# Attention sum of a graph network: f32 steps become two products of split rows, table stored in units of two banks

**Trace summary.** The page is one execution under the profiler, slowest core; times in us unless marked ns, Lnnn a source line. Parts: engine busy times, 40 slices in busy tenths (PEclk is TensorE's granted clock), DMA queues, the critical chain, the costliest instruction groups (busy, mean ns, idle before and its releaser), DMA issues.

```text
span 6558.0 us, 77567 instructions
## 1 busy us (share of the span) xinstructions
PE 5181.5 (79%) x19175; PEld 3636.4 (55%) x19176; DVE 3946.1 (60%) x9442; ACT 1591.9 (24%) x3091; POOL 3601.9 (55%) x3549
## 2 busy tenths in 40 slices
PE   5999996999998777777666666539999997766766
PEld 4777775777776433434344444318887785333333
DVE  4444446666665666666666666686666665555555
ACT  2444443444444000000122222213333331000000
POOL 0000005777775777777677777613333334777776
PEclk8999998999999777777788888859999998677666
DMA  5888986666665444444677777636776674444443
GB/s 212 342 342 342 346 342 206 217 215 218 215 214 190 124 123 124 124 124 124 198 243 244 242 243 242 188 101 229 244 238 236 233 238 162 117 116 116 117 117 111
DMA packets 483436, 1330.95 MB, mean 203 GB/s; under 512 B 138722, under 2 KB 263500, under 8 KB 413317
## 3 DMA queue, kind: packets, MB, share of 16 engines
q1 hardware_dynamic: 322613, 883.66, 37.8%
q0 software_dynamic: 160464, 443.17, 23.7%
HBM read 688.06 MB, written 638.42 MB: 202 GB/s over the span
## 4 chain that ended last, share of the span: by engine, by line
PE 63%; DVE 12%; issue 10%; POOL 6%; DMA 5%; ACT 2%; SPq 2%; DVEq 1%; POOLq 0%; ACTq 0%
PE ps L1405 26%; PE ps L1580 10%; PE ps L1429 8%; PE ps L1384 6%; PE ps L1563 5%; PE ps L1369 4%; POOL ring L634 3%; DMA work<-place_dram 2%; POOL A L634 2%; DVE W L819 2%; DVE A L819 2%; ACT ring_r L1190 1%; SPq L480 1%; DVE A_r L766 1%; DVEq L785 1%
## 5 line engine op out<-in xcount | busy, mean ns | idle before, releaser
L622 POOL DMA_INDIRECT ring<-table,idx x2490 | 2365.8, 950 | 1836.5 <-DVEq L843 974.0
L1405 PE MATMUL ps<-ring,W 128*128 128x256 f32 x3320 | 1197.3, 479 | 429.6 <-DVE W L819 256.6
L1405 PEld LDWEIGHTS ps<-ring,W 128*128 128x128 f32 x3320 | 686.2, 230 | 863.1 <-issue 418.3
L819 DVE TENSOR_SCALAR W<-iota,dloc,norm 128x128 f32<-128x128 f32 x1660 | 597.4, 361 | 768.9 <-PE ps L1405 760.8
L1405 PE MATMUL ps<-ring,A 128*128 128x256 f32 x1660 | 732.6, 549 | 260.3 <-DVE A L819 197.8
L647 POOL TENSOR_TENSOR ring<-ring,work 128x1024 f32<-128x1024 f32 x208 | 409.6, 1970 | 802.6 <-DMA ring<-rows_dram 802.4
L1580 PE MATMUL ps<-W_r,work_r 128*128 128x512 f32 x1960 | 701.7, 441 | 0.0
L837 DVE TENSOR_TENSOR X<-X,ps 128x256 f32 x1660 | 687.7, 414 | 16.0 <-PE ps L1405 14.0
L1405 PEld LDWEIGHTS ps<-ring,A 128*128 128x128 f32 x1660 | 347.1, 252 | 610.3 <-DVE A L819 340.7
L1384 PE MATMUL ps<-ring_r,work_r 128*128 128x512 f32 x1568 | 541.0, 398 | 72.3 <-DVE A_r L766 50.2
L1429 PE MATMUL ps<-W_r,work_r 128*128 128x512 f32 x1568 | 558.3, 439 | 0.0
(11 more groups left out here) (239 smaller groups left out, 7393.4 us busy)
## 6 DMA issues: line engine op xcount, KB each, us to landing
table<-A SPq DMA_DIRECT2D x294, 1024.0 KB, 5.0
ring<-rows_dram SPq DMA_DIRECT2D x208, 528.0 KB, 4.7
table<-A SPq DMA_DIRECT2D x49, 1280.0 KB, 5.4
table<-W SPq DMA_DIRECT2D x49, 1280.0 KB, 7.0
rows_dram<-ring SPq DMA_DIRECT2D x52, 1056.0 KB, 4.6
rows_dram<-A SPq DMA_DIRECT2D x52, 1056.0 KB, 4.6
xb_dram<-W SPq DMA_DIRECT2D x49, 1024.0 KB, 3.9
ring<-table,idx POOLq DMA_INDIRECT x2490, 2.8
```

What stands on the lines that cost most here:

```text
L622: pool.indirect_dma_start(out=f_ring[:, s % NR, :], out_offset=None, in_=src, in_offset=bass.IndirectOffsetOnAxis(ap=idx[:, s:s + 1], axis ...
L819: return dve.tensor_scalar(marks_[:, k % G, :], iota[:, :], dloc[:, k:k + 1], norm[:, k:k + 1], ALU.is_equal, ALU.mult).then_inc(wk.onehot ...
L1405: pe.matmul(ps[:, s % banks, 0:D], marks_[:, s % G, :], f_ring[:, s % NR, :], start=True, stop=True).then_inc(wk.step_done, 1)
```

**Starting point.**

| what | value |
|---|---|
| median of 3 runs | 6558.67 us (6558.53 to 6560.01) |
| the profiled execution's own time, and its span | 6559.8 us, 6558.0 us |
| TensorE, VectorE, GpSimd, ScalarE busy over the span | 79%, 60%, 55%, 24% |
| the stage's steps (L1563), first and last start | 4364.7 and 5459.3 us |
| 4800 to 5040 us: busy TensorE, VectorE, ScalarE, GpSimd | 237.07, 162.76, 73.74, 90.57 us of 240 |
| the same stretch: granted TensorE clock, DMA share | 1.00, 0.70 |
| marks of a chunk (L1090): shortest, median, longest | 676, 686, 2446 ns |
| copy to a high half, 128x1024 (L1299) | 1.06 us |
| issue by SyncE of one chunk's two loads (L522, L525) | 0.33 and 0.43 to 0.46 us |
| 4382 to 4402 us: granted clock, TensorE busy | 0.50, 6.74 us of 20 |

**Reference program.**

```python
# layer 2 (attention), per edge e and head h
out   = segment_sum(h_src * ex[..., None], dst) / max(segment_sum(ex, dst), 1e-10)
x     = layernorm(x + out.reshape(n, 256) + bias)
# layer 3, first line: the table with all 20 relations
h_all = einsum('ni,rio->nro', x, weight3)        # 6250 x 20 x 256
```

**Modification.** Each step's f32 product becomes two products in the single-pass f32 type (F32R): marks x high halves and marks x low halves, added in the same PSUM bank. ScalarE makes the high halves of a chunk (`rows_high`, into two buffers), GpSimd makes the low halves (`rows_low`, rows minus high halves, one chunk behind its weighing, written over the rows in the ring slot). The marks are written to a tile of that type. A window's table is stored in 5 units of two banks (512 KB) from 4 buffers, in place of 2 units of five banks (1280 KB) from 2 buffers. Some semaphores of an earlier stage are used again.

```diff
--- before.py
+++ after.py
@@ -77,8 +77,8 @@
 
         XF = sb("X", [P, max(NWIN * D, NW1 * GROW)])
         X = XF[:, 0:NWIN * D].rearrange("p (w c) -> p w c", c=D)
-        A, A_r = sb_both("A", [P, 2 * NSC + 16])
-        W, W_r = sb_both("W", [P, 2 * NSC])
+        A, A_r = sb_both("A", [P, 2 * NSC + 32])
+        W, W_r = sb_both("W", [P, 2 * NSC + 32])
         dloc = sb("dloc", [P, KP + G])
         norm = sb("norm", [P, KP + G])
         srcf = sb("srcf", [P, KP])
@@ -88,14 +88,14 @@
         order = sb("order", [1, 64], U8)
         ring, ring_r = sb_both("ring", [P, U, GROW])
         onehot = sb("onehot", [P, G, P])
-        targets1 = sb("targets1", [P, G * P])
+        targets1, targets1_r = sb_both("targets1", [P, G * P])
         enc = A[:, NSC + 64:NSC + 64 + 4 * HROW].rearrange("p (n e c) -> p n e c", n=2, e=2)
         prod = A[:, NSC + 1280:NSC + 1280 + 4 * HROW].rearrange("p (n e c) -> p n e c", n=2, e=2)
         work, work_r = sb_both("work", [P, 2048])
         ident = sb("ident", [P, P])
         iota = sb("iota", [P, P])
         ix = sb("ix", [P, RH, G], I32)
-        stat = sb("stat", [P, 4, NWIN])
+        stat = sb("stat", [P, 4, KC])
         enc_w = sb("enc_w", [96, HROW])
         enc_b = sb("enc_b", [96, HROW], BF16)
         S = sb("S", [P, G, HEADS])
@@ -150,13 +150,16 @@
         S_BANKS = R3 * D // 512
         s_acc = XF[:, 0:NW1 * GROW].rearrange("p (w c) -> p w c", c=GROW)
         s_rows = [ring[:, c * CH:(c + 1) * CH, :] for c in range(U // CH)]
-        s_marks = targets1[:, :].rearrange("p (s e) -> p s e", e=P)
+        s_marks = targets1_r[:, :].rearrange("p (s e) -> p s e", e=P)
         s_ex = work[:, 0:4 * CH * HEADS].rearrange("p (c k h) -> p c k h", c=4, h=HEADS)
         s_high = W_r[:, 0:WS].rearrange("p (c n) -> p c n", c=2)
         s_low = A_r[:, 0:WS].rearrange("p (c n) -> p c n", c=2)
-        s_unit = [A[:, WS:WS + WS // 4], W[:, WS:WS + WS // 4]]
-        s_raw = [u[:, 0:1024].rearrange("p (c n) -> p c n", c=2) for u in s_unit]
-        assert KP % CH == 0 and BLK == CH and WS + WS // 4 <= 2 * NSC and S_BANKS % 2 == 0
+        UNITS = S_BANKS // 2
+        s_unit = [t[:, WS + v * 1024:WS + (v + 1) * 1024] for t in (A, W) for v in range(2)]
+        s_raw = [u.rearrange("p (c n) -> p c n", c=2) for u in s_unit[0:2]]
+        s_row_high = [t[:, WS + 2048:WS + 2048 + CH * GROW].rearrange("p (s c) -> p s c", c=GROW) for t in (A_r, W_r)]
+        s_row_low = [ring_r[:, c * CH:(c + 1) * CH, :] for c in range(U // CH)]
+        assert KP % CH == 0 and BLK == CH and WS + 2048 + CH * GROW <= 2 * NSC + 32 and S_BANKS % 2 == 0
         NR = U
         SB = 3
         last_acc = A[:, 0:NWIN * D].rearrange("p (w c) -> p w c", c=D)
@@ -287,7 +290,10 @@
         s_exp, s_weighed, s_marked, s_done, s_added, s_ln = (sem("s_" + n) for n in ("exp", "weighed", "marked", "done", "added", "ln"))
         s_w_high, s_w_low, s_xt_high, s_xt_ready, s_bank_full, s_bank_free = (
             sem("s_" + n) for n in ("w_high", "w_low", "xt_high", "xt_ready", "bank_full", "bank_free"))
-        s_raw_in, s_unit_free = ([sem(f"s_{n}{u}") for u in range(2)] for n in ("raw_in", "unit_free"))
+        s_raw_in, raw_before = l_s_in[0:2], [16 * BASES * len(range(u, NW1, 3)) for u in range(2)]
+        s_unit_free, units_before = l_t_free, 16 * NW1
+        s_rows_high = sem("s_rows_high")
+        s_rows_low = [sem(f"s_rows_low{u}") for u in range(2)]
 
         PHASES = ([("setup", None), ("layer0", None)] + [("fused", walk0), ("gat", walk1)] +
                   [("scores", None), ("softmax", None),
@@ -525,9 +531,10 @@
                     sp.dma_start(s_rows[c % 4], rows_dram[c // 2, :, half:half + CH * GROW].rearrange("p (s c) -> p s c", c=GROW)
                                  ).then_inc(s_row[c % 4], 16)
 
-                def store_unit(q, v):
-                    sp.wait_ge(s_bank_free, S_BANKS * q + S_BANKS // 2 * (v + 1))
-                    sp.dma_start(tab[bass.ds(at[q], 1), :, v * WS // 4:(v + 1) * WS // 4].squeeze(0), s_unit[v]).then_inc(s_unit_free[v], 16)
+                def store_unit(q, n):
+                    sp.wait_ge(s_bank_free, S_BANKS * q + 2 * (n + 1))
+                    v = (UNITS * q + n) % 4
+                    sp.dma_start(tab[bass.ds(at[q], 1), :, n * 1024:(n + 1) * 1024].squeeze(0), s_unit[v]).then_inc(s_unit_free[v], 16)
 
                 for c in range(4):
                     load_rows(c)
@@ -555,13 +562,12 @@
                             sp.dma_start(x3_rows[bass.ds(at[p], 1)].squeeze(0), f_xs[:, g % 2, :]).then_inc(f_x_out[g % 2], 16)
                             if p + 2 < NW1:
                                 load_x(p + 2)
-                        if j == 11 and q >= 0:
-                            store_unit(q, 0)
-                        if j == 2 and q >= 1:
-                            store_unit(q - 1, 1)
-                store_unit(NW1 - 1, 1)
+                        for n in range(UNITS):
+                            if j == BANK_TICKS[2 * n + 1] + 2 and q >= 0:
+                                store_unit(q, n)
+                for u in range(4):
+                    sp.wait_ge(s_unit_free[u], units_before + 16 * len(range(u, UNITS * NW1, 4)))
                 for u in range(2):
-                    sp.wait_ge(s_unit_free[u], 16 * NW1)
                     sp.wait_ge(f_x_out[u], 16 * ((3 * NW1 + 1 - u) // 2))
 
             def last_stores(wk):
@@ -640,11 +646,18 @@
                 pool.memset(XF[:, 0:NW1 * GROW], 0.0)
 
             def weigh(_):
+                def rows_low(c):
+                    pool.wait_ge(s_rows_high, c + 1)
+                    pool.tensor_tensor(s_row_low[c % 4], s_rows[c % 4], s_row_high[c % 2].bitcast(F32), ALU.subtract).then_inc(s_rows_low[0], 1)
+
                 for c in range(CHUNKS):
                     rows_ = s_rows[c % 4][:, :, HEADS:GROW].rearrange("p k (h d) -> p k h d", d=HD)
                     pool.wait_ge(s_row[c % 4], 16 * (c // 4 + 1))
                     pool.wait_ge(s_ex_in[c % 4], 16 * (c // 4 + 1))
                     pool.tensor_tensor(rows_, rows_, s_ex[:, c % 4].unsqueeze(3).to_broadcast([P, CH, HEADS, HD]), ALU.mult).then_inc(s_weighed, 1)
+                    if c >= 1:
+                        rows_low(c - 1)
+                rows_low(CHUNKS - 1)
 
             run(pool, {"setup": setup, "fused": fused_gathers, "gat": fused_gathers, "last": fused_gathers, "scores": scores, "softmax": clear, "sum": weigh})
 
@@ -1295,24 +1308,35 @@
 
                 def high(b):
                     bank = slice(b * 512, (b + 1) * 512)
-                    act.wait_ge(s_raw_in[b % 2], 32 * (b // 2 + 1))
+                    act.wait_ge(s_raw_in[b % 2], raw_before[b % 2] + 32 * (b // 2 + 1))
                     act.activation(s_high[:, :, bank], s_raw[b % 2], ACT.Copy).then_inc(s_w_high, 1)
 
+                def rows_high(c):
+                    act.wait_ge(s_weighed, c + 1)
+                    act.wait_ge(s_exp, c + 1)
+                    if c >= 2:
+                        act.wait_ge(s_done, CH * (c - 1))
+                    act.activation(s_row_high[c % 2], s_rows[c % 4], ACT.Copy).then_inc(s_rows_high, 1)
+
                 def evacuate_bank(q, b):
-                    v, n = b // (S_BANKS // 2), b % (S_BANKS // 2)
-                    if n == 0 and q >= 1:
-                        act.wait_ge(s_unit_free[v], 16 * q)
+                    u, n = UNITS * q + b // 2, b % 2
+                    v = u % 4
+                    if n == 0 and u >= 4:
+                        act.wait_ge(s_unit_free[v], units_before + 16 * (u // 4))
                     act.wait_ge(s_bank_full, S_BANKS * q + b + 1)
                     act.activation(s_unit[v][:, n * 512:(n + 1) * 512], ps[:, SB + 1 + (S_BANKS * q + b) % 4, :], ACT.Copy).then_inc(s_bank_free, 1)
 
                 for c in range(2):
                     exps(c)
+                rows_high(0)
                 for k in range(NW1 + 2):
                     p, q = k - 1, k - 2
                     for j in range(SLOT):
                         s = k * SLOT + j
                         if s % CH == 1 and s // CH + 2 < CHUNKS:
                             exps(s // CH + 2)
+                        if s % CH == 0 and s // CH + 1 < CHUNKS:
+                            rows_high(s // CH + 1)
                         if k == 0 and 3 <= j < 3 + S_BANKS:
                             high(j - 3)
                         if 0 <= p < NW1 and j == 7:
@@ -1556,11 +1580,12 @@
                     c = s // CH
                     if s % CH == 0:
                         pe.wait_ge(s_marked, c + 1)
-                        pe.wait_ge(s_weighed, c + 1)
-                        pe.wait_ge(s_exp, c + 1)
+                        pe.wait_ge(s_rows_high, c + 1)
+                        pe.wait_ge(s_rows_low[0], c + 1)
                     if s >= SB:
                         pe.wait_ge(s_added, s - SB + 1)
```

(3 more changed lines are left out.)

**Forecast.** GpSimd with VectorE's exclusion (5.0 us) and the ring (4.9 us) were to bound chunks at about 5.05 us, saving near 35 us in all; the first two windows lose about 10 us. Forecast 6534 us, 8 in 10 between 6430 and 6640.

**Effect.** New time over old: 1.0187, so slower.

The changed kernel takes 6683.42 us (median of 8 runs, 6671.8 to 6691.15) beside 6559.34 us for the kernel before in the same rounds: ratio 1.0187, 95% interval 1.0176 to 1.0198. It is 1.9% slower; the forecast was 6534 us.

A forecast was written before the change was run, and what follows sets the result against it.

The forecast's parts named there:

- 4.5 us for TensorE: Attention-sum stage: a four-step chunk's TensorE time, 5.2 us before, less 0.7 us from replacing f32 steps by single-pass products.
- 5.0 us for GpSimd with the exclusion: Per chunk: GpSimd's two operations, 4.0 us, plus some 1.0 us of VectorE work that cannot run beside them.
- 4.9 us for the ring's round: Row buffer slots: load issue 0.8, landing 4.8, weighing 2.0, low half 2.1 us, 9.7 us over two chunks.
- GpSimd's new operation: Low halves on GpSimd, once per chunk: claimed as long as its first operation, the weighing, 1.97 us.
- The exclusion: GpSimd and VectorE exclude one another: some 1.0 us of VectorE work per chunk added to GpSimd's four us.
- TensorE's saving: Each step: two single-pass products at 0.14 us each for one f32 step of 0.455 us, removing 0.17 us.
- The way to slower: Low halves late behind loads and VectorE's locks, 5.6 us chunks, lower TensorE clock: 6640 us; slower overall had chance 0.33.
- The first 34 steps: First two windows, without table products: claimed to lose about 10 us to GpSimd.
- The stores in smaller units: Table stores: claimed to move the same bytes; no cost was put on them.

**Why the prediction was wrong.**

**The main cause.** The change makes TensorE's work shorter and the kernel slower because of the low halves that GpSimd computes once per chunk (four steps). With that operation left out, the second product of a step reading the high halves instead and everything else of the change kept, the kernel took 6448 us in one run, 1.8% less than before the change; with it 6683 us, 1.9% more. It costs 1.12 us in a chunk of 5.80 us. It does so in two ways that cover for each other. GpSimd and VectorE exclude one another, so VectorE's marks (the 0/1 operand of the products) take up to 3.0 us in place of 0.68 us, its small operations up to 2.7 us in place of 0.17 to 0.42 us, and the adds behind them come late; and TensorE waits in order for the low half itself. Taking only the marks out of the exclusion gave 75 us back. Taking only TensorE's wait away, the low halves still computed and not used, gave at most about 10 us, which is within the noise. The two together gave 186 us.

**The step that failed: the chunk was taken as the largest of separate limits, with no waits between them.** The prediction had 4.5 us for TensorE, 5.0 us for GpSimd with the exclusion and 4.9 us for the ring's round, and set the chunk to 5.05 us. It took 5.80 us, though no engine is busy more than 82% of the time. The ring's round shows what was missing. From the step that frees a slot, over the load and the weighing, to the low half that GpSimd makes next, the prediction summed 9.7 us for two chunks. Over chunks 20 to 199 the trace has 11.8 us on average: 1.06 us until the rows' load is issued (0.8 us in the prediction), 4.82 us until it lands, 0.99 us of waiting for GpSimd, which is still at an older low half (put at nothing), 2.04 us of weighing, 0.21 us until the low half starts, and 2.66 us for it (2.1 us). That is 5.9 us a chunk. This low half ends on average 0.1 us after TensorE's last step of the chunk before; before the change the rows were ready 8.2 us ahead of that step. With no room left each delay is handed on. In the worst such case looked at, a blocked small operation of VectorE delayed the row that SyncE stores in order, the next rows were loaded 4.0 us late, GpSimd stood idle for 5.6 us with the last chunk's low half still to do, and TensorE stopped for 2.5 us. This fits what single repairs gave: putting GpSimd's low half ahead of the next weighing took away its waits for rows and put waits for the high halves in their place (6704 us), and letting TensorE run without the low halves made it wait for the adds (6674 us).

**GpSimd's new operation was sized too short.** It was put at the length of the weighing, 2.0 to 2.1 us, as it has about as many elements. It takes 2.41 us at its shortest and 2.65 us on average. Both its inputs are full tensors, where the weighing has one that is repeated 32 times along the row; that this makes the difference was not tested. With the weighing GpSimd is busy 4.68 us a chunk, not 4.0 us. The Trainium skill, page "GPSIMD Engine Reference", section "3.1 Elementwise — side-by-side cycle accounting", gives 4497 ns for a two-input f32 operation of 2048 elements; scaled to 1056 that is an estimate of 2.3 us. The trace agrees within 0.1 us for the low half and not for the weighing, whose 1024 elements took 1.90 us.

**The exclusion was seen but charged to GpSimd alone.** The prediction added some 1.0 us of VectorE's work to GpSimd's 4 us. GpSimd's two operations were stretched by only 0.37 us a chunk (4.68 us against 1.90 and 2.41 us at their shortest). What the prediction left out is the other side: VectorE waits too, with all that stands behind in its queue. Over the stage its marks took 277 us in place of 226 us, and four small operations per window 307 us in place of 141 us. Together that is 1.0 us a chunk of an engine whose adds TensorE needs within three steps. With the marks' node numbers read from PSUM the marks stayed under 0.70 us, and the kernel took 1.15% less than the changed one. This fits the Trainium skill, page "SBUF — State Buffer", section "🔬 SBUF: two separate sides", by which the shared pair of ports is an exclusive lock that a VectorE operation in a two-port mode, or with two SBUF inputs against a GpSimd one that reads SBUF, needs, the loser waiting for the whole instruction.

**TensorE's saving was right, if a little small.** The prediction took 0.28 us for a step of two single-pass products in place of 0.455 us in f32. The trace shows 0.24 us: the products start 0.12 us apart. By these spacings TensorE alone could do a chunk in 0.86 us less. With the low halves out, its busy time fell from 5.17 to 4.43 us a chunk, about the 4.5 us of the prediction, and the chunk from 5.25 to 4.68 us.

**The way to slower was named, and its price was close but too low.** The prediction's rival was late low halves, 5.6 us a chunk and a lower clock, 6640 us. Measured are 5.80 us, a granted clock of 0.95 in place of 1.00, and 6683 us. TensorE's busy time grew by 0.33 us a chunk against the kernel without low halves, of which the clock accounts for at most 0.29 us. The clock is no cause of its own: it fell after a wait of TensorE, and was back at 1.00 with the low halves out.

**Smaller points.** The first 34 steps lost 8.4 us, where about 10 us were forecast. The stores in smaller units were taken to change nothing, since the bytes are the same; with them alone the kernel before took 0.18% more, about 12 us. Moving the low halves to VectorE, where an undisturbed one takes 1.25 us, was no way out either: 6745 us. The kernel with both edits (marks out of the exclusion, TensorE not waiting) took 6498 us, and by the ratios of 0.990 and 0.982 it lies about 55 us above the one without low halves. How these 55 us divide is open; GpSimd was busy 90% of the chunk there, and VectorE's small operations were still stretched. No run gave the ring more slots or took the row stores out of SyncE's queue, so what the late loads cost by themselves is not shown.

**What to carry to other kernels.**

When work is taken off a saturated engine by giving a helper engine a second pass over the same data, add up the helper's time, the time of whatever it excludes, and the order in which results are wanted. Where two or three such limits come close to one another (4.5, 4.9 and 5.0 us here), expect some waits on top of the largest limit (5.80 us here). Where two waits cover for each other, a single repair shows too little: try the two together before dropping either. Where both inputs of a VectorE operation lie in SBUF and GpSimd is busy, try to read one of them from PSUM, as for the marks here.

**What the runs showed of the hardware.**

- VectorE's marks took 0.68 us with one input in PSUM, as with both in SBUF when undisturbed, and their longest went from 3.00 us to 0.69 us.
- GpSimd's subtraction of two full 128x1056 tensors took 2.41 us at the shortest and 1.30 us for 128x528, its multiplication of 128x1024 by a repeated operand 1.90 us.
- Even an operation on 8 columns of VectorE (0.17 us alone) took 1.87 us beside a GpSimd operation.
- With one full input in SBUF it depended on the operation: the batch-norm statistics of 128x256 took 0.41 to 0.43 us in all 49 cases of the changed kernel's stage, a TENSOR_SCALAR on 128x256 0.41 to 2.70 us.
- Two single-pass products of 264 columns with a weight load each start 0.12 us apart at full clock, about half of the 0.23 us of the 512-column ones.
